# Transposing DMAs from SyncE in place of TensorE transposes in the group bodies of an attention and mixture-of-experts layer

## The chip, the cores and the metric

One core of a Trainium2 chip runs the program. The metric is the device time of one execution in microseconds (us): the median of the runs shown is 1734.41 us.

## The reference

The input x is 2 sequences of 2048 tokens with 512 features. The layer is a normalised linear attention with 16 heads of 32, and behind it a mixture of 8 experts (2 for each token) with a shared expert:

```python
qkv = layernorm(x) @ W_qkv.T
q, k, v = split(qkv)                      # per head, phi = elu + 1 on q and k
out = q * cumsum(k * v) / (q * cumsum(k) + EPS)
x = x + layernorm(out @ W_out.T * HD ** (-0.5))
xn2 = layernorm(x)
probs = softmax(xn2 @ router_weight.T); two best, normalised
moe = sum over e of (silu(gate) * up @ down_proj[e].T) * combine[:, e]
shared = silu(xn2 @ sh_gate_w.T) * (xn2 @ sh_up_w.T) @ sh_down_w.T
x = x + layernorm(moe + sigmoid(xn2 @ shared_gate_w.T) * shared)
```

## The kernel before

The 4096 tokens are 8 groups of 512 (GROUPS, GROUP), each of GT = 4 tiles of 128. The two sequences alternate, so that group n belongs to sequence b = n % 2. All engines run through the same table ORDER of named steps (line 69): group 0 in the cut "first", groups 1 to 6 in a hardware loop of two bodies, group 7 in the cut "last", then a tail. Body n does the attention of group n and, between its steps, the shared expert of group n - 1 in 22 units ("sh", 0 to 21), 11 for each half of its 512 tokens; a unit is 24 matmuls of 256 columns for gate and up, and 6 of 512 columns for down, two units late. Group 0 has no shared expert yet; it splits weights instead. After the tail 71 slots of 128 gathered tokens go through the experts, and a last pass adds and normalises.

Products are made in fp16 pieces: each operand is a high and a low half (for x_p: 512 columns high, 512 low, in one tile of 1024), and `products` (L1055) issues three matmuls, high with high, high with low, low with high.

TensorE needs tokens along the free dimension, so the rows x_p (normalised x) and xn2_p (normalised second input) must be transposed. This is what the change touches:

- "x_split" (ACT L625, DVE L759) writes the high and low half of x_p for group n + 1; semaphore s_xl counts its four tiles.
- "x_T": `transposes` (L1061) makes 32 transposes of 128 by 128 on TensorE into banks 0 to 3; `transposed` copies two banks by ACT (L631) and two by DVE (L766) into xnT_p. Group n + 1's q, k, v ("qkv", 0) read it.
- "xn2" (DVE L752 and L900, ACT L689) makes the rows xn2_p; its float rows xn2_f lie in the same bytes as x_p. s_xn2l counts the low halves. SyncE then stores xn2_p (L457).
- "xn2_T" does the same with xn2_p into xn2T_p, which the next body's router logits ("logits") and its shared-expert units read.

In group 0 the first q, k, v wait for all four low parts of the weight (s_wlo, L739), and the projection "out" for all four attended chunks (s_al). SyncE's queue holds, in the order of the table, the loads for the experts' maxima (L439), the stores of shared outputs (L432), of x2 (L453) and xn2 (L457), and the load of x for group n + 2 (L465).

Of the kernel before, what the change touches and what calls it, by code (L numbers as in the profile page):

```python
# [5 lines left out]
P = 128  # L6
# [111 lines left out]
def build_program(nc, x, w_qkv, w_out, w_gates, w_sh_gate, w_sh_up, w_sh_down, w_gate_up, w_down_main, w_down_tail, out):  # L118
# [21 lines left out]
    with ExitStack() as ctx:  # L140
# [206 lines left out]
        s_xh, s_xl, s_t1, s_t1a, s_t1v = sem("x_hi"), sem("x_lo"), sem("x_T"), sem("x_T_out_act"), sem("x_T_out_dve")  # L347
        s_t2, s_t2a, s_t2v = sem("xn2_T"), sem("xn2_T_out_act"), sem("xn2_T_out_dve")
# [39 lines left out]
        def sync_program(sp):  # L388
# [35 lines left out]

            def body(n, b, i, order):
                for name, k in order:
                    if name == "sh_out":
# [26 lines left out]
                    if name == "xn2":  # L454
                        sp.wait_ge(s_xn2l, n * GT + GT)
                        alone(sp, "sp")
                        sp.dma_start(group_of(xn2_g, b, i), xn2_p[b]).then_inc(s_x2s[b], 16)  # L457
                    if name == "xn2_T":
                        sp.wait_ge(s_x2s[b], i * 32 + 32)
# [138 lines left out]
        def act_program(act):  # L598
# [46 lines left out]
            def body(n, b, i, order):  # L645
                first = isinstance(n, int) and n == 0
                for name, k in order:
# [58 lines left out]
            transposed(0, s_t1, s_t1a, xnT_p)  # L706
# [6 lines left out]
        def vector_program(dve):  # L713
# [76 lines left out]
            transposed(0, s_t1, s_t1v, xnT_p)  # L790
# [40 lines left out]
            def body(n, b, i, order):  # L831
                first = isinstance(n, int) and n == 0
                for name, k in order:
# [53 lines left out]
                    if name == "x_T":  # L887
                        transposed(n + 1, s_t1, s_t1v, xnT_p)
# [7 lines left out]
                    if name == "xn2":  # L896
                        normalize(LN_X2, n, xn2_f, x_in[b], s_xn2)
# [4 lines left out]
                    if name == "xn2_T":  # L902
                        transposed(n, s_t2, s_t2v, xn2T_p)
                        if first:
                            shared_lows(2 * KC, None)
# [146 lines left out]
        def tensor_program(pe):  # L1052
# [28 lines left out]
            def body(n, b, i, order):  # L1081
                first = isinstance(n, int) and n == 0
                for name, k in order:
                    if name == "qkv":
                        s = n * KC + k
                        if k == 0:
                            pe.wait_ge(s_t1a, (n + 1) * (KC // 2))
                            pe.wait_ge(s_t1v, (n + 1) * (KC // 2))
                            if first:
                                pe.wait_ge(s_wlo, SPLIT_QKV)  # L1090
# [11 lines left out]
                    if name == "out":  # L1102
# [3 lines left out]
                        if not first:  # L1106
                            pe.wait_ge(s_idx, n)
# [519 lines left out]
```

## Time and profile before

| | |
|---|---|
| runs of before | 1733.52, 1734.41, 1737.07 us |
| profiled execution | 1739.73 us, span 1738.0 us |
| mean granted clock of TensorE | 0.950 |
| TensorE busy | 1538.1 us (88%) |
| DVE busy | 1068.8 us (61%) |
| ACT busy | 673.9 us (39%) |
| POOL busy | 570.7 us (33%) |
| TensorE's share of the chain that ended last | 72% |

The profile is one execution. A busy time is the sum over the whole span, which has stages with different limits: group 0 until about 172 us, groups 1 to 7 until about 1119 us, the tail until about 1220 us, and the experts and the last pass behind it. The granted clock is a share of 2.4 GHz. Line numbers are those of the kernel before; in the changed kernel the same statements stand some 20 lines lower.

### The profile page before, as it was taken

What the parts mean: (1) busy time and instruction counts of PE and PEld (TensorE: products, weight loads), DVE (VectorE), ACT (ScalarE), POOL (GpSimd) and SP (SyncE); (2) the same over time, 40 slices, a digit from 0 to 9 for tenths busy, and PEclk for the clock granted to TensorE, in tenths of its full rate; (3) what the DMA queues carried; (4) which work ended last, traced back from release to release, by engine and by line L of the source; (5) the groups of instructions that cost most, each with busy time, mean ns of one, the idle gap of its engine ahead of it and who ended that gap; (6) DMA issues with size and microseconds to landing.
All of it is one profiled execution on the core that took longest, in us unless ns stands there. A gap on an engine that the chain in (4) does not pass through costs nothing.

```text
span 1738.0 us, 32127 instructions
## 1 busy us (share of the span) xinstructions
PE 1538.1 (88%) x11161; PEld 999.8 (58%) x11162; DVE 1068.8 (61%) x1916; ACT 673.9 (39%) x1072; POOL 570.7 (33%) x533
## 2 busy tenths in 40 slices
PE   2523999999899999999999999989999999999960
PEld 1212667667566666666766766757566666666640
DVE  6767776775586587486586585665345544434347
ACT  3125533443443443443343443324344444333315
POOL 2232224224132332331421431430234433444427
PEclk8766999999999999999999999989999999999985
DMA  9001102202201301300310211133265456555585
GB/s 365 10 0 69 39 30 55 66 26 61 56 21 42 80 27 42 80 24 24 94 32 24 70 51 55 62 125 113 55 135 126 85 130 157 121 123 124 114 256 202
DMA packets 71456, 146.41 MB, mean 84 GB/s; under 512 B 17968, under 2 KB 17968, under 8 KB 69808
## 3 DMA queue, kind: packets, MB, share of 16 engines
q1 hardware_dynamic: 52416, 103.13, 18.6%
q0 software_dynamic: 18928, 41.76, 11.9%
q8 instruction: 74, 1.21, 0.3%
q14 instruction: 38, 0.31, 0.1%
HBM read 91.32 MB, written 53.54 MB: 83 GB/s over the span
## 4 chain that ended last, share of the span: by engine, by line
PE 72%; DVE 16%; issue 5%; DMA 3%; ACT 2%; POOL 1%; POOLq 0%; DVEq 0%; ACTq 0%; SPq 0%
PE bank L1057 16%; PE bank L1058 16%; PE bank L1059 16%; PE bank L1486 7%; PE bank L1488 7%; PE bank L1487 7%; DVE work L864 2%; DMA work<-xn_rows,tok 2%; DVE work L847 2%; PE bank L1066 2%; PE bank L1496 2%; DVE work L752 1%; PE bank L1524 1%; DVE bn_st L1457 1%; DVE expert_w L770 1%
## 5 line engine op out<-in xcount | busy, mean ns | idle before, releaser
L1057 PE MATMUL bank<-work,expert_w 128*128 128x256 f16 (+1 forms) x1792 | 534.2, 298 | 35.8 <-ACT expert_w L658 17.3
L1058 PE MATMUL bank<-work,expert_w 128*128 128x256 f16 (+1 forms) x1792 | 534.1, 298 | 0.0
L1059 PE MATMUL bank<-work,expert_w 128*128 128x256 f16 (+1 forms) x1792 | 533.5, 298 | 0.0
L1486 PE MATMUL bank<-expert_w,work 128*128 (+1 forms) x781 | 259.5, 332 | 3.4 <-issue 2.2
L1488 PE MATMUL bank<-expert_w,work 128*128 (+1 forms) x781 | 259.1, 332 | 0.0
L1487 PE MATMUL bank<-expert_w,work 128*128 (+1 forms) x781 | 259.0, 332 | 0.0
L1057 PEld LDWEIGHTS bank<-work,expert_w 128*128 128x128 f16 x1792 | 176.3, 98 | 116.2 <-issue 22.7
L1058 PEld LDWEIGHTS bank<-work,expert_w 128*128 128x128 f16 x1792 | 176.2, 98 | 77.7 <-issue 4.5
L1059 PEld LDWEIGHTS bank<-work,expert_w 128*128 128x128 f16 x1792 | 176.4, 98 | 64.5 <-issue 5.2
L1312 POOL DMA_INDIRECT ffn_rows<-work,tok x71 | 113.7, 1602 | 261.5 <-DVE work L1433 217.7
L698 ACT ACTIVATE expert_w<-bank,w_inv 128x256 f32<-128x256 f32 x176 | 82.5, 469 | 191.6 <-PE bank L1059 191.4
L1057 PE MATMUL bank<-expert_w 128*128 128x512 f16 x352 | 133.9, 381 | 19.8 <-DVE expert_w L770 19.2
L770 DVE TENSOR_TENSOR expert_w<-expert_w 128x256 f16<-128x256 f32 x176 | 103.0, 585 | 59.7 <-ACT expert_w L635 58.7
L1059 PE MATMUL bank<-expert_w 128*128 128x512 f16 x352 | 133.9, 380 | 0.0
L1058 PE MATMUL bank<-expert_w 128*128 128x512 f16 x352 | 133.9, 380 | 0.0
L972 DVE SCALAR_TENSOR_TENSOR expert_w<-expert_w,h_scale,bank 128x256 f32<-128x256 f32 x176 | 83.6, 475 | 81.6 <-ACT expert_w L698 81.5
L635 ACT ACTIVATE expert_w<-expert_w 128x256 f16<-128x256 f32 x176 | 72.3, 411 | 120.6 <-DVE expert_w L972 120.6
L545 POOL TENSOR_TENSOR expert_w<-expert_w 128x512 f32<-128x512 f32 x32 | 40.7, 1272 | 217.7 <-ACT expert_w L663 217.7
L864 DVE RECIPROCAL work<-work 128x512 f32<-128x512 f32 x32 | 107.0, 3343 | 4.5 <-POOL work L552 4.5
L1488 PEld LDWEIGHTS bank<-expert_w,work 128*128 128x128 f16 (+1 forms) x781 | 76.5, 98 | 54.5
L1486 PEld LDWEIGHTS bank<-expert_w,work 128*128 128x128 f16 (+1 forms) x781 | 76.7, 98 | 47.4 <-issue 4.5
L557 POOL TENSOR_TENSOR work<-work 128x512 f16<-128x512 f32 x32 | 36.9, 1155 | 198.7 <-ACT work L669 184.6
(200 smaller groups left out, 2413.9 us busy)
## 6 DMA issues: line engine op xcount, KB each, us to landing
expert_w<-w_gate_up_in SPq DMA_DIRECT2D x32, 352.0 KB, 3.1
work<-w_gate_up_in SPq DMA_DIRECT2D x8, 1408.0 KB, 6.7
work<-x_in SPq DMA_DIRECT2D x8, 1024.0 KB, 8.8
x_rows<-work SPq DMA_DIRECT2D x8, 1024.0 KB, 4.4
xn_rows<-work SPq DMA_DIRECT2D x8, 1024.0 KB, 4.9
ffn_rows<-expert_w SPq DMA_DIRECT2D x32, 256.0 KB, 2.1
expert_w<-ffn_rows SPq DMA_DIRECT2D x8, 1024.0 KB, 8.5
expert_w<-w_down_main_in SPq DMA_DIRECT2D x16, 256.0 KB, 2.6
```

Of the source, the lines that this page charges most:

```text
L635: nc.scalar.activation(sh_hp[r][0], sh_h[r], ACT.Copy).then_inc(s_hh, 1)
L698: nc.scalar.activation(sh_act[k % 2], banks[4 + k % 2][:, 0:HALF], ACT.Silu, scale=inv[:, SHG:SHG + 1]).then_inc(s_sg, 1)
L770: nc.vector.tensor_tensor(sh_hp[r][1], sh_h[r], sh_hp[r][0], ALU.subtract).then_inc(s_hl, 1)
L864: nc.vector.reciprocal(sums[r][:, 1, :], sums[r][:, 1, :]).then_inc(s_rec, 1)
L972: nc.vector.scalar_tensor_tensor(sh_h[(odd + k) % 4], sh_act[k % 2], h_scale[:], banks[4 + k % 2][:, HALF:2 * HALF], ALU.mult, ALU.mult).t ...
L1057: nc.tensor.matmul(bank, left[0], right[0], start=first, stop=False)
L1058: nc.tensor.matmul(bank, left[0], right[1], start=False, stop=False)
L1059: return nc.tensor.matmul(bank, left[1], right[0], start=False, stop=last)
L1312: pool.indirect_dma_start(out=ffn_rows, out_offset=bass.IndirectOffsetOnAxis(ap=tok[:, r8, 0:1], axis=0), in_=y_sb[r], in_offset=None, com ...
L1486: nc.tensor.matmul(bank, left[0], right[0], start=first, stop=False)
L1487: nc.tensor.matmul(bank, left[0], right[1], start=False, stop=False)
L1488: return nc.tensor.matmul(bank, left[1], right[0], start=False, stop=last)
```

## The change

The rows are transposed by DMAs with transposition that SyncE issues, one for each tile of 128 rows (8 squares of 128 by 128). The wait, the transposes and the copies of "x_T" and "xn2_T" leave TensorE, ACT and DVE; only group 0's own x is still transposed by TensorE (s_t0). SyncE issues x_T tile by tile as s_xl counts. For xn2_T it issues tiles 0 and 1 at "xn2", and tiles 2 and 3 at "xn2_T", after the last gate/up product that reads these columns of xn2T_p. DVE waits for x_T before it writes xn2_f over x_p. In group 0 the first q, k, v and the projection run chunk by chunk ("kc-major").

```diff
+            def transpose(rows, t, dst, done):
+
+                sp.dma_start(dst.rearrange("p (c n) -> p c n", c=2 * KC)[:, :, t * P:(t + 1) * P], rows[:, t, :],
+                             transpose=True).then_inc(done, 16)
...
+                    if name == "x_T":
+                        for t in range(GT):
+                            sp.wait_ge(s_xl, n * GT + GT + t + 1)
+                            alone(sp, "sp")
+                            transpose(x_p, t, xnT_p, s_t1)
...
                     if name == "xn2":
+                        if not isinstance(n, int) or n:
+                            sp.wait_ge(s_gu, n * UNITS - SHC)
+                            alone(sp, "sp")
+                        for t in range(HT_TILES):
+                            sp.wait_ge(s_xn2l, n * GT + t + 1)
+                            alone(sp, "sp")
+                            transpose(xn2_p[b], t, xn2T_p, s_t2)
                         sp.wait_ge(s_xn2l, n * GT + GT)
                         alone(sp, "sp")
                         sp.dma_start(group_of(xn2_g, b, i), xn2_p[b]).then_inc(s_x2s[b], 16)
                     if name == "xn2_T":
+                        if not isinstance(n, int) or n:
+                            sp.wait_ge(s_gu, n * UNITS)
+                            alone(sp, "sp")
+                        for t in range(HT_TILES, GT):
+                            transpose(xn2_p[b], t, xn2T_p, s_t2)
+                        sp.wait_ge(s_t2, n * 64 + 64)
+                        alone(sp, "sp")
...
-                    if name == "x_T":
-                        transposed(n + 1, s_t1, s_t1a, xnT_p)
-                        if first:
-                            split_shared(5, 2 * KC)
+                    if name == "x_T" and first:
+                        split_shared(5, 2 * KC)
-                    if name == "xn2_T":
-                        transposed(n, s_t2, s_t2a, xn2T_p)
-                        if first:
-                            split_shared(2 * KC, None)
+                    if name == "xn2_T" and first:
+                        split_shared(2 * KC, None)
...
-                    if name == "x_T":
-                        transposed(n + 1, s_t1, s_t1v, xnT_p)
...
                     if name == "xn2":
+                        if not isinstance(n, int) or n < GROUPS - 1:
+                            dve.wait_ge(s_t1, n * 64 + 64)
+                            alone(dve, "dve")
                         normalize(LN_X2, n, xn2_f, x_in[b], s_xn2)
...
                     if name == "qkv":
                         s = n * KC + k
                         if k == 0:
-                            pe.wait_ge(s_t1a, (n + 1) * (KC // 2))
-                            pe.wait_ge(s_t1v, (n + 1) * (KC // 2))
                             if first:
-                                pe.wait_ge(s_wlo, SPLIT_QKV)
+                                pe.wait_ge(s_t0a, KC // 2)
+                                pe.wait_ge(s_t0v, KC // 2)
+                                for kc in range(KC):
+                                    pe.wait_ge(s_wlo, kc + 1)
+                                    for r, made in enumerate((s_q, s_k, s_v)):
+                                        last = products(banks[r][:], [p[:, r * D:r * D + P] for p in qkv_p[kc]],
+                                                        [p[:, kc, :] for p in xnT], kc == 0, kc == KC - 1)
+                                        if kc == KC - 1:
+                                            last.then_inc(made, 1)
+                                continue
                             else:
-                                pe.wait_ge(s_t2a, n * (KC // 2))
-                                pe.wait_ge(s_t2v, n * (KC // 2))
+                                pe.wait_ge(s_t1, n * 64)
...
                     if name == "out":
-                        pe.wait_ge(s_al, n * KC + KC + 2)
                         if first:
                             pe.wait_ge(s_wlo, SPLIT_ATTN)
-                        if not first:
-                            pe.wait_ge(s_idx, n)
+                            pe.wait_ge(s_kv, KC)
+                            for kc in range(KC):
+                                pe.wait_ge(s_al, kc + 1 + 2)
+                                for t in range(GT):
+                                    last = products(banks[t][:], [p[:, kc, t * P:(t + 1) * P] for p in aT],
+                                                    [p[:, kc * D:(kc + 1) * D] for p in wo_p], kc == 0, kc == KC - 1)
+                                    if kc == KC - 1:
+                                        last.then_inc(s_y, 1)
+                            continue
+                        pe.wait_ge(s_al, n * KC + KC + 2)
+                        pe.wait_ge(s_idx, n)
                         for t in range(GT):
                             for kc in range(KC):
                                 last = products(banks[t][:], [p[:, kc, t * P:(t + 1) * P] for p in aT],
                                                 [p[:, kc * D:(kc + 1) * D] for p in wo_p], kc == 0, kc == KC - 1)
                             last.then_inc(s_y, 1)
-                    if name == "x_T":
-                        pe.wait_ge(s_xl, n * GT + 2 * GT)
-                        pe.wait_ge(s_yo, n * GT + GT)
...
-                    if name == "xn2_T":
-                        pe.wait_ge(s_xn2l, n * GT + GT)
...
-                        transposes(xn2_p[b], s_t2)
                     if name == "logits":
-                        pe.wait_ge(s_t2a, n * (KC // 2))
-                        pe.wait_ge(s_t2v, n * (KC // 2))
+                        pe.wait_ge(s_t2, n * 64)
+                        pe.wait_ge(s_yo, n * GT)
```

How the change moves instructions is shown at three places. TensorE at the end of the second looped body, from the last gate/up product's down unit to the next group's q (bank0) and the logits (bank3); bank6 and bank7 take the down products of "sh_end". Before:

```order
L1059 MATMUL bank7<-expert_w 128x512
L1122 ISA [waits xn2_lo]
L1066 MATMUL bank0<-ident16,work 128x128 [waits x_T_out_dve,x_T_out_act]
L1066 MATMUL bank0<-ident16,work 128x128 x7
L1066 MATMUL bank1<-ident16,work 128x128 x8
L1066 MATMUL bank2<-ident16,work 128x128 x8
L1066 MATMUL bank3<-ident16,work 128x128 x8
L1057 MATMUL bank6<-expert_w 128x512 [waits sh_hidden_lo]
...
L1057 MATMUL bank3<-gates_hi,work 128x9 [waits xn2_T_out_dve,xn2_T_out_act]
```

And with the change:

```order
L1078 MATMUL bank7<-expert_w 128x512
L1076 MATMUL bank6<-expert_w 128x512 [waits sh_hidden_lo]
...
L1118 ISA
L1119 REGISTER_ALU [waits x_T]
L1076 MATMUL bank0<-work,expert_w 128x512 [waits projection_out]
...
L1076 MATMUL bank3<-gates_hi,work 128x9 [waits projection_out,xn2_T]
```

The 32 transposes between the down products are gone, q, k, v wait for x_T alone, and the wait for xn2_T has moved behind them, to the logits.

SyncE in the first looped body, from x_T to the load of x (L463 stores x2, L474 stores xn2, L489 loads x). Before, with L453, L457 and L465 for the same:

```order
L453 ISA [waits x2]
L453 DMA x_rows<-work 128x4x512
L457 ISA [waits xn2_lo]
L457 DMA xn_rows<-work 128x4x1024
L459 ISA
L465 ISA [waits x2_stored1,xn2]
L465 DMA work<-x_in 128x4x512
```

With the change, from the last of the four x_T DMAs:

```order
L427 DMA_TRANSPOSE work<-work 128x8x128 [waits x_lo]
L461 REGISTER_ALU
L463 ISA [waits x2]
L463 DMA x_rows<-work 128x4x512
L466 ISA
L469 REGISTER_ALU [waits sh_gate_up]
L427 DMA_TRANSPOSE work<-work 128x8x128 [waits xn2_lo]
L469 REGISTER_ALU
L427 DMA_TRANSPOSE work<-work 128x8x128 [waits xn2_lo]
L474 ISA [waits xn2_lo]
L474 DMA xn_rows<-work 128x4x1024
L427 DMA_TRANSPOSE work<-work 128x8x128 [waits sh_gate_up]
```

Behind these stand one more DMA_TRANSPOSE, the wait for xn2_T and the load L489; the store of xn2 now has two transposing DMAs ahead of it, and the load of x four and a wait.

DVE in the first looped body at "x_T" and "z" (L752 is `normalize`, L770 and L972 are the shared expert's). Before:

```order
L770 TENSOR_TENSOR expert_w<-expert_w 128x256 [waits sh_hidden_hi]
L971 REGISTER_ALU
L972 SCALAR_TENSOR_TENSOR expert_w<-expert_w,h_scale,bank 128x256 [waits sh_silu]
L766 COPY work<-bank 128x2x512 [waits x_T] x2
L752 TENSOR_SCALAR work<-work,mean_var,rstd 128x512 [waits rstd1]
```

With the change, at "xn2", where the wait for x_T now stands:

```order
L990 REGISTER_ALU
L991 SCALAR_TENSOR_TENSOR expert_w<-expert_w,h_scale,bank 128x256 [waits sh_silu]
L916 ISA
L772 TENSOR_SCALAR work<-work,mean_var,rstd 128x512 [waits x_T,rstd2]
L772 TENSOR_SCALAR work<-work,mean_var,rstd 128x512 x3
L921 SCALAR_TENSOR_TENSOR work<-work 128x512 [waits xn2_hi] x4
```

The copies L766 are gone from "x_T", and the first L772 of "xn2" waits for the transposing DMAs.

## Rows read from the trace of the kernel before

**Rows 1.** Busy time in stretches: stretch, its length, us busy (instructions) of each engine, clock.
```profile
core 0: us, PE busy (x) PEld busy (x) DVE busy (x) ACT busy (x) POOL busy (x), PEclk, DMA share, GB/s
302.30:436.80 134.50, 132.98 (x979) 88.33 (x978) 92.04 (x166) 56.00 (x96) 42.42 (x40) 1.00 0.21 52
```

**Rows 2.** Timeline of TensorE in group 1: start, us, engine, line, operation.
```profile
254.64 0.38 PE L1059 MATMUL bank<-expert_w,work 128*128 128x512 f16 x1
...
263.27 0.27 PE L1057 MATMUL bank<-work,expert_w 128*128 128x256 f16 x1
...
271.10 1.95 PE L1066 MATMUL bank<-ident,work 128*128 128x128 f16 x32
272.89 0.27 PE L1057 MATMUL bank<-work,expert_w 128*128 128x256 f16 x1
```

**Rows 3.** TensorE's waits over the span: us in total, times, longest.
```profile
PE bank L1066 <- DVE work L900: 20.1, 1, 20.1
...
PE bank L1057 <- issue: 7.3, 2, 4.9
```

**Rows 4.** DMA issues by line: times, KB each, median us from issue to landing.
```profile
xn_rows<-work SPq DMA_DIRECT2D x8, 1024.0 KB, 4.9
ffn_rows<-expert_w SPq DMA_DIRECT2D x32, 256.0 KB, 2.1
```

**Rows 5.** The chain that ended last, in the experts' stage: start, us, what.
```profile
1285.91 9.01 DMA work<-xn_rows,tok
```

**Rows 6.** Timeline of DVE in group 1; in brackets idle time before, and its releaser.
```profile
264.71 2.50 DVE L759 SCALAR_TENSOR_TENSOR work<-work 128x512 f16<-128x512 f32 x4 [9.53 <-ACT work L625]
...
285.29 1.92 DVE L752 TENSOR_SCALAR work<-work,mean_var,rstd 128x512 f32<-128x512 f32 x4 [0.77 <-POOL rstd L524]
287.12 2.49 DVE L900 SCALAR_TENSOR_TENSOR work<-work 128x512 f16<-128x512 f32 x4
```

**Rows 7.** Timeline of SyncE's DMA issues in group 1.
```profile
290.31 0.40 SPq L457 DMA_DIRECT2D xn_rows<-work  x1
299.24 0.41 SPq L465 DMA_DIRECT2D work<-x_in  x1
```

**Rows 8.** Timeline of ACT in group 1: the last unit's silu.
```profile
299.20 0.47 ACT L698 ACTIVATE expert_w<-bank,w_inv 128x256 f32<-128x256 f32 x1 [2.48 <-PE bank L1059]
```

**Rows 9.** Timeline of DVE in group 0.
```profile
26.84 7.01 DVE L739 SCALAR_TENSOR_TENSOR expert_w<-expert_w,w_scale 128x1536 f16<-128x1536 f32 x4 [0.44 <-ACT expert_w L607]
...
43.16 0.69 DVE L839 SCALAR_TENSOR_TENSOR expert_w<-expert_w 128x512 f32<-128x512 f32 x1 [3.38 <-ACT expert_w L661]
44.44 0.75 DVE L842 SCALAR_TENSOR_TENSOR expert_w<-expert_w,w_inv,bank 128x512 f32<-128x512 f32 x1 [0.59 <-PE bank L1059]
...
127.27 8.06 DVE L739 SCALAR_TENSOR_TENSOR expert_w<-expert_w,w_scale 128x1408 f16<-128x1408 f32 x5
136.55 2.47 DVE L743 BATCH_NORM_STATS2 bn_st<-work 128x6 f32<-128x512 f32 x4 [1.23 <-ACT work L675]
...
139.47 2.46 DVE L759 SCALAR_TENSOR_TENSOR work<-work 128x512 f16<-128x512 f32 x4
...
145.97 3.80 DVE L752 TENSOR_SCALAR work<-work,mean_var,rstd 128x512 f32<-128x512 f32 x4
...
162.73 2.50 DVE L900 SCALAR_TENSOR_TENSOR work<-work 128x512 f16<-128x512 f32 x4
```

**Rows 10.** Timeline of TensorE: starts of group 0's first product, its projection, group 1's logits.
```profile
33.99 0.58 PE L1057 MATMUL bank<-work,expert_w 128*128 128x512 f16 x1 [8.32 <-DVE expert_w L739]
...
122.96 0.61 PE L1057 MATMUL bank<-expert_w,work 128*128 128x512 f16 x1 [31.22 <-POOL work L557]
...
177.45 0.17 PE L1057 MATMUL bank<-gates_hi,work 128*128 128x9 f16 x1
```

**Rows 11.** Timeline of ACT in group 0: the projection read out.
```profile
131.95 1.98 ACT L675 ACTIVATE work<-bank,y_inv 128x512 f32<-128x512 f32 x3
```

**Rows 12.** Timeline of ACT at the end of group 7: the last silu.
```profile
1115.90 0.47 ACT L698 ACTIVATE expert_w<-bank,w_inv 128x256 f32<-128x256 f32 x1 [2.48 <-PE bank L1059]
```

**Rows 13.** Timeline of TensorE at the start of the tail.
```profile
1121.37 0.17 PE L1057 MATMUL bank<-gates_hi,work 128*128 128x9 f16 x1
```

More of the change, by code:

```diff
@@ L346, in build_program @@
         s_xn, s_z, s_x2, s_xn2, s_xn2h, s_xn2l = (sem(k) for k in ("xn", "z", "x2", "xn2", "xn2_hi", "xn2_lo"))
-        s_xh, s_xl, s_t1, s_t1a, s_t1v = sem("x_hi"), sem("x_lo"), sem("x_T"), sem("x_T_out_act"), sem("x_T_out_dve")
-        s_t2, s_t2a, s_t2v = sem("xn2_T"), sem("xn2_T_out_act"), sem("xn2_T_out_dve")
+        s_xh, s_xl, s_t1, s_t2 = sem("x_hi"), sem("x_lo"), sem("x_T"), sem("xn2_T")
+        s_t0, s_t0a, s_t0v = sem("first_x_T"), sem("first_x_T_out_act"), sem("first_x_T_out_dve")
         s_q, s_k, s_v = sem("q"), sem("k"), sem("v")
@@ L705, in act_program @@
             x_split(0, xn[0])
-            transposed(0, s_t1, s_t1a, xnT_p)
+            transposed(0, s_t0, s_t0a, xnT_p)
             act.wait_ge(s_sc, 1)
@@ L789, in vector_program @@
             nc.vector.tensor_scalar(a_scale[:], rp[:, QKV:QKV + 1], A_TOP, None, ALU.mult).then_inc(s_sc, 1)
-            transposed(0, s_t1, s_t1v, xnT_p)
+            transposed(0, s_t0, s_t0v, xnT_p)
             for c in range(KC):
@@ L901, in body @@
                                                            ALU.mult, ALU.subtract).then_inc(s_xn2l, 1)
-                    if name == "xn2_T":
-                        transposed(n, s_t2, s_t2v, xn2T_p)
-                        if first:
-                            shared_lows(2 * KC, None)
+                    if name == "xn2_T" and first:
+                        shared_lows(2 * KC, None)
                     if name == "top":
@@ L1112, in body @@
                             last.then_inc(s_y, 1)
-                    if name == "x_T":
-                        pe.wait_ge(s_xl, n * GT + 2 * GT)
-                        pe.wait_ge(s_yo, n * GT + GT)
-                        transposes(x_p, s_t1)
-                    if name == "xn2_T":
-                        pe.wait_ge(s_xn2l, n * GT + GT)
-                        if isinstance(n, int) and n == GROUPS - 1:
-                            pe.wait_ge(s_yo, n * GT + GT)
-                        else:
-                            pe.wait_ge(s_t1a, (n + 2) * (KC // 2))
-                            pe.wait_ge(s_t1v, (n + 2) * (KC // 2))
-                        transposes(xn2_p[b], s_t2)
                     if name == "logits":
-                        pe.wait_ge(s_t2a, n * (KC // 2))
-                        pe.wait_ge(s_t2v, n * (KC // 2))
+                        pe.wait_ge(s_t2, n * 64)
+                        pe.wait_ge(s_yo, n * GT)
                         for t in range(GT):
@@ L1161, in tensor_program @@
             pe.wait_ge(s_xl, GT)
-            transposes(x_p, s_t1)
+            transposes(x_p, s_t0)
             bodies(pe.Fori, body, body)
```

## The prediction

> **What bounds the kernel now.** I read the stretch table first. A looped group takes 134.5 us, and in it TensorE is busy for 132.98 us at a granted clock of 1.00, that is 2.4 GHz, while DVE, ACT and POOL are busy for 92, 56 and 42 us [rows 1]. So in the loop whatever leaves TensorE's queue shortens the kernel, provided that nothing new makes it wait. The timeline gives the price of what leaves: 32 transposes start at 271.10 and the next matmul at 272.89, so one set takes 1.79 us; 40 matmuls of 512 columns from 254.64 to 263.27 give the pitch of the others, 0.216 us [rows 2]. The list of TensorE's waits shows where this does not hold: 20.1 us for the low half of xn2 (DVE L900), once, which is group 0, and 7.3 us in two waits on nothing visible [rows 3]. Group 0 is paced by DVE, ACT and POOL, so there I follow their chain, not TensorE's work.
>
> **The price that the trace does not hold.** No DMA transposes before. One of the new ones moves 128 rows of 2 KB, 256 KB. Let p be the time from one to the next in SyncE's queue and L the time the last needs to land after its turn. From below: a 256 KB store lands in 2.1 us and a 1 MB one in 4.9, so 768 KB more cost 2.8 us, or 0.9 us for 256 KB [rows 4]. From above: the exposed gather of 128 rows of 2 KB takes 9.0 us [rows 5]. I take p = 2.1, the whole landing of the 256 KB store, because that is the row of the same size, on the same hardware queue, out of SBUF in whole rows; the gather goes through POOL's software queue and ends in rows chosen by index. L is inside that 2.1. Both ends stay for the range.
>
> A rule of the Trainium skill speaks against the change: VectorE: DVE Perf Modes, section The three transpose paths, gives a 128 by 128 square of 2-byte numbers 390 ns on TensorE and 1309 ns by DMA, and advises TensorE where the result may lie in PSUM. By it eight squares would cost an estimated 10.5 us a DMA, above my upper end, and the second rival would hold; here the trace has TensorE at 1.79/32 = 0.056 us a square, and no run yet shows the DMA. The Trainium skill also says the opposite: in Advanced Engine Details and Errata, section X-Bar Transpose (TRN2), such DMAs are as fast as plain ones, which would put p near the lower end.
>
> **Groups 1 to 6.** Each loses two sets on TensorE: 12 x 1.79 = 21.5 us, all on the path [rows 1, 2]. The copies out of PSUM leave ACT and DVE too, at no gain. Three covers must hold.
> - x_T: the first low half is written 0.6 us into DVE's L759 run, at 265.3; the new wait on DVE stands before L752 at 285.29 [rows 6]. Four DMAs have 20 us: they need 8.4, and fail from p = 5. Behind that wait on DVE stand xn2 and then the shared experts' hidden tiles, for which TensorE waits, so a late x_T stalls TensorE within a few units.
> - xn2_T, first half: issued as its rows appear at 287.7 and later [rows 6], ahead of the 1 MB store that was issued at 290.31 [rows 7]; its columns of the buffer are long free. The store is up to 4 us later, and nothing waits for it soon.
> - xn2_T, second half: SyncE now waits for the last gate/up product, done at 299.2 [rows 8]. TensorE then has three down products (18 matmuls) and the next group's first q, k, v (36), 54 x 0.216 = 11.7 us, before the router's logits need it. Two DMAs need 4.2 and fail from p = 5.8. Behind this wait SyncE holds the load of x, now at 299.24 [rows 7], the sh_out stores and the expert loads for the maxima; they slip by some 5 us, and x is read half a group later.
>
> **Group 0.** (a) The first q, k, v start after one low part (26.84 + 7.01/4 = 28.6) instead of four (33.99), 5.4 us sooner [rows 9, 10]. What follows on DVE waits 3.38 us for ACT and 0.59 for TensorE [rows 9], so the chain can gain 4.0 at most; as q, k and v now come out together at the end, I take 3.5. From there to the projection the chain is DVE, POOL and ACT and moves along. (b) The projection began at 122.96, after a wait of 31.2 us for POOL [rows 10]; done chunk by chunk, most of its TensorE time fits into that wait. But ACT starts reading it out at 131.95 behind weight splits [rows 11], and DVE is in its weight parts until 127.27 + 8.06 = 135.33, so y's statistics gain only their idle 1.23 us: 4.7 with (a) [rows 9]. (c) Between the end of x's low halves (139.47 + 2.46 = 141.9) and L752 at 145.97 lie the transposes and copies, 4.0 us, which go [rows 9]. L752 and the chain to xn2's low halves come 8.8 us sooner: the first at 162.73 + 0.6 - 8.8 = 154.5. (d) Now SyncE has four DMAs and the store between them: 154.5 + 4 x 2.1 + 0.4 = 163.3, and 2.8 more for the store's bytes in front of the second pair [rows 4, 9]: 166.1. q, k, v of group 1 no longer wait for xn2_T and are done by then. The logits come at 166.1 instead of 177.45, 11.3 us sooner [rows 10]. But TensorE has idled, and after an idle stretch it ran at the lower level: 36 matmuls took at most 44.44 - 33.99 = 10.4 us instead of 7.8 [rows 9, 10]. That is 2.6 us back, and **8.7 us** are left. At p = 0.9 it would be about 12, at p = 4.5 a loss of 1.
>
> **The end of group 7.** No q, k, v follow to hide the second half. The last gate/up is done at 1115.9 [rows 12] and the logits ran at 1121.37 [rows 13]; two DMAs end at 1115.9 + 4.2 = 1120.1, so 1.3 us are won, and at p = 4.5 3.5 us lost. Take 1.
>
> **Sum:** 21.5 + 8.7 + 1 = 31.2 us. The profiled execution took 1739.7 us, 5.3 above the median of the runs shown; so 1708.5 for it and 1734.4 - 31.2 = **1703 us** for the median.
>
> **Rivals.**
> 1. *Half the gain.* In the loop the shared experts' ACT-DVE chain takes over where TensorE's pause is gone, or p is 3 to 4.5, so that group 0 gives nothing. With only xn2_T's sets won (6 x 1.79 = 10.7) and half of group 0 (4): 1720. Against it: DVE is busy for 92 of 134.5 us and loses copies where TensorE loses transposes [rows 1]. For it: DVE's runs around x_T are long, L752 alone 1.9 to 3.8 us [rows 6, 9].
> 2. *Slower: the transposing DMAs are late.* Place: DVE's wait for x_T and TensorE's for xn2_T; it decides from p = 5. At p = 6, x_T is 4 us late, the first half of xn2_T ends at 291.7 + 12 = 303.7, the second at 315.7, when the logits were due at 299.2 + 11.7 = 310.9: some 9 us a group against 3.6 won, over 7 groups +38, group 0 and the end +7 and +4: 1783. At p = 9 the four of each set take 36 us and the loss is about 30 us a group: beyond 1900. For it: 256-byte pieces that change places between partitions resemble no store here, and 9.0 us is a row. Against it: the store's 2.1. The first of the two rules above points here.
> 3. *Nothing:* TensorE's visible waits grow by what it lost, as with the two unexplained waits of 7.3 us at the loop's back edge [rows 3], which could lengthen when transposes fill the DMA engines there: 1731 to 1738.
>
> **How the numbers follow.** Forecast 0.64 (1695 to 1712), rival 1 0.14 (1712 to 1731), rival 2 0.17 (1740 up), rival 3 0.05. The range 1692 to 1731 holds the first two; it spans p from 0.9 to about 4.3. About 0.2%, 3.5 us, is what a measurement can tell from no change. Faster: 0.64 + 0.14 = 0.78; same 0.05; slower 0.17.
>
> **What would show it.** Right: looped groups near 131 us with TensorE still at 99%; DVE's L772 (the old L752) in xn2 waiting for POOL, not for a DMA; the logits waiting for nothing in groups 2 to 7; in group 1 a wait of the logits for a transposing DMA, near 166 us; DMAs of 2 us in SyncE's queue. Wrong: transposes 5 us apart or more, TensorE idle before the logits of every group, or shared-expert products waiting for DVE after x_T.

## The result, and the profile after

The changed kernel took 1708.30 us (median of 4 runs, 1701.88 to 1711.01) beside 1735.43 us for the kernel before, measured with it (4 runs, 1733.52 to 1737.07): a ratio of 0.9841, 95% interval 0.9818 to 0.9865, or 27.1 us. The profiled execution of the changed kernel took 1701.88 us, its fastest run, so the two profiles lie further apart (1739.73 - 1701.88 = 37.9 us) than the medians.

The loop first. TensorE computes the router's logits once in each body, so the time from one logits to the next is the length of one body. "Way back" is the jump of the hardware loop from the end of its second body to the start of its first. The stretch table for the third such stretch, which holds no way back:

```profile
core 0: us, PE busy (x) PEld busy (x) DVE busy (x) ACT busy (x) POOL busy (x), PEclk, DMA share, GB/s
...
434.30:565.28 130.98, 129.47 (x916) 84.69 (x915) 89.59 (x161) 52.20 (x92) 42.39 (x41) 1.00 0.24 61
```

TensorE is still busy for 99% of it at the granted clock of 1.00 [rows 1], and it is 134.66 - 130.98 = 3.68 us shorter than the same stretch before. The time from logits to logits, each read from TensorE's timeline, shows which stretches repeat. The second and the fourth hold the way back of the hardware loop:

| us from logits to logits | 1 | 2 (way back) | 3 | 4 (way back) | 5 | 6 | 7, to the tail |
|---|---|---|---|---|---|---|---|
| before | 134.99 | 141.66 | 134.66 | 138.79 | 134.66 | 134.54 | 124.62 |
| changed | 132.81 | 136.71 | 130.98 | 135.25 | 130.96 | 130.87 | 124.13 |
| changed, a second profile (experiment 1) | 132.70 | 143.85 | 130.98 | 137.79 | 130.97 | 130.85 | 126.39 |
| before, early scatter (8) | 134.63 | 136.18 | 134.66 | 136.05 | 134.64 | 134.53 | 124.64 |
| changed, early scatter (7) | 132.81 | 133.55 | 131.00 | 135.29 | 130.99 | 130.89 | 124.01 |
| the same with unused transposes (9) | 136.21 | 135.75 | 134.53 | 135.60 | 134.52 | 134.42 | 123.97 |

Group 0 and the ends. Timeline of VectorE in group 0 of the changed kernel; then, in TensorE's, the first product of group 1, its logits and those of the tail:

```profile
27.19 7.00 DVE L759 SCALAR_TENSOR_TENSOR expert_w<-expert_w,w_scale 128x1536 f16<-128x1536 f32 x4 [0.44 <-ACT expert_w L631]
...
131.94 2.46 DVE L763 BATCH_NORM_STATS2 bn_st<-work 128x6 f32<-128x512 f32 x4
...
137.23 3.80 DVE L772 TENSOR_SCALAR work<-work,mean_var,rstd 128x512 f32<-128x512 f32 x4
...
152.15 1.91 DVE L772 TENSOR_SCALAR work<-work,mean_var,rstd 128x512 f32<-128x512 f32 x4 [1.41 <-POOL rstd L548]
153.98 2.49 DVE L921 SCALAR_TENSOR_TENSOR work<-work 128x512 f16<-128x512 f32 x4
```

```profile
143.08 0.60 PE L1076 MATMUL bank<-work,expert_w 128*128 128x512 f16 x1 [20.25 <-DMA work<-work]
...
164.78 0.19 PE L1076 MATMUL bank<-gates_hi,work 128*128 128x9 f16 x1 [11.20 <-DMA work<-work]
...
1086.49 0.18 PE L1076 MATMUL bank<-gates_hi,work 128*128 128x9 f16 x1 [0.67 <-DMA work<-work]
```

Against [rows 9] the weights' low parts start at the same time (27.19 and 26.84), y's statistics come 4.6 us sooner, z (the first L772) 8.7, the low halves of xn2 8.75; the second L772 waits for POOL, not for a DMA. The logits of group 1 come 12.67 us sooner [rows 10] and wait 11.20 us for a transposing DMA.

The DMAs, by issue and in SyncE's timeline of group 1:

```profile
xn_rows<-work SPq DMA_DIRECT2D x8, 1024.0 KB, 7.3
...
work<-work SPq DMA_TRANSPOSE x60, 3.3
```

```profile
275.14 2.66 SPq L427 DMA_TRANSPOSE work<-work  x2
278.08 0.41 SPq L474 DMA_DIRECT2D xn_rows<-work  x1
286.20 2.61 SPq L427 DMA_TRANSPOSE work<-work  x2
294.54 0.41 SPq L489 DMA_DIRECT2D work<-x_in  x1
...
296.62 0.47 SPq L449 DMA_DIRECT2D expert_w<-w_gate_up_in  x1
```

Here L427 issues the transposing DMAs, L474 the store of xn2, L489 the load of x and L449 the load of an "expert piece", a part of an expert's weights whose maximum VectorE measures. Two transposing DMAs occupy the queue for 2.61 us, so the next can follow after 1.3; from issue to landing the median is 3.3. But the load of x (L489), which stands behind the wait for the second half, goes out at 294.54, 8.34 us after that half was issued, where one issue and one landing make 1.3 + 3.3 = 4.6. The store of xn2 takes 7.3 us to land, 4.9 before [rows 4].

### The profile page after: what moved, and what is told of

Same layout as the page of the kernel before. It is cut to its first block, busy times and chain, and to the rows that moved or that the text cites. A ratio compares the mean times of both kernels' runs of the same rounds, so it can differ in the third digit from the quotient of the medians.

```text
span 1700.1 us, 31243 instructions
## 1 busy us (share of the span) xinstructions
PE 1509.6 (89%) x10681; PEld 970.0 (57%) x10682; DVE 1049.5 (62%) x1886; ACT 645.2 (38%) x1042; POOL 570.9 (34%) x533
## 4 chain that ended last, share of the span: by engine, by line
PE 69%; DVE 17%; issue 5%; DMA 4%; ACT 2%; POOL 1%; SPq 1%; POOLq 0%; DVEq 0%; ACTq 0%
PE bank L1076 15%; PE bank L1078 15%; PE bank L1077 15%; PE bank L1508 7%; PE bank L1510 7%; PE bank L1509 7%; DVE work L884 2%; DMA work<-xn_rows,tok 2%; DVE work L867 2%; PE bank L1518 2%; DVE work L772 2%; DVE expert_w L759 1%; PE bank L1546 1%; DVE bn_st L1479 1%; DVE expert_w L790 1%
```

## The experiments

The experiments ran on three chips, each time beside runs of the kernel before, so ratios to before are compared; on one chip ran experiments 2, 4 and 6 and the first of 3, on the next 1, 5 and 7, on the third 8 to 10 and the second of 3. The expectations call the stretches of the table loosely: "group 1" is the first, "groups 2, 4 and 6" the third, fifth and sixth, "group 3" and "groups 3 and 5" those with the way back.

**1. The changed kernel again**, unchanged.

> The changed kernel unchanged, to see which of its stretches repeat from one profiled execution to another. Groups 2, 4 and 6 (logits to logits) should take 130.9 to 131.0 us again. Theory A: the stretches that held the loop's way back (group 3 above all, 136.71 us before, 139.6 to 146.6 in the four kernels that came after) and group 1 (132.81) differ by several us from run to run, and where they are long, the second half of the xn2 transposes landed late, VectorE waited for the expert piece that it measures, and TensorE waited over 3 us for VectorE's low halves. Theory B (those stretches belong to the edits, not to the run): 132.8 and 136.7 again within 0.5 us, and a time near 1702.

Measured: 1715.77 us (1715.36 to 1716.60), ratio 0.9855, interval 0.9839 to 0.9871. Theory A held but for the first stretch, which repeated (132.70 and 132.81 us): the undisturbed stretches repeat to 0.03 us, the second took 143.85 us in place of 136.71. What stretched it, in the timelines of SyncE, VectorE and TensorE, and in the stretch table; the first line of VectorE and of TensorE is the first profile's, for comparison:

```profile
285.78 2.61 SPq L427 DMA_TRANSPOSE work<-work  x2
295.97 0.41 SPq L489 DMA_DIRECT2D work<-x_in  x1
...
298.05 0.38 SPq L449 DMA_DIRECT2D expert_w<-w_gate_up_in  x1
```

```profile
303.31 0.89 DVE L974 TENSOR_REDUCE expert_max<-expert_w 128x704 f32 x1 [0.69 <-DMA expert_w<-w_gate_up_in]
...
305.04 0.89 DVE L974 TENSOR_REDUCE expert_max<-expert_w 128x704 f32 x1 [2.85 <-DMA expert_w<-w_gate_up_in]
...
309.01 0.42 DVE L790 TENSOR_TENSOR expert_w<-expert_w 128x256 f16<-128x256 f32 x1
```

```profile
307.85 0.38 PE L1076 MATMUL bank<-expert_w 128*128 128x512 f16 x1 [1.03 <-DVE expert_w L790]
...
309.58 0.58 PE L1076 MATMUL bank<-expert_w 128*128 128x512 f16 x1 [3.18 <-DVE expert_w L790]
...
431.25 0.61 PE L1076 MATMUL bank<-work,expert_w 128*128 128x512 f16 x1 [6.48 <-issue]
```

```profile
304.00:316.00 12.00, 8.82 (x47) 4.54 (x45) 9.01 (x29) 4.03 (x8) 1.18 (x2) 0.86 0.11 32
...
431.00:439.00 8.00, 7.75 (x27) 3.16 (x28) 0.00 (x0) 2.89 (x4) 0.00 (x0) 0.73 0.78 239
```

In order: SyncE's wait for the second half ended 10.2 us after its issue, at 295.97, and the next expert piece went out at 298.05 in place of 296.62. VectorE, which measures that piece ahead of its top-8 and its low halves, waited 2.85 us for it, 0.69 in the first profile. TensorE waited 3.18 us for a low half, 1.03 in the first profile, and then ran with a mean granted clock of 0.86, that is partly at the lower of its two levels; the same 12 us of the first profile are at 1.00. At the way back TensorE waited 6.48 us for nothing that the profile shows, 3.32 in the first profile, and ran at 0.73 behind it (0.80 in the first). SyncE's wait for the second half ended in the same microsecond, at 431.65, but the one does not release the other: in the one-by-one kernel of experiment 4 TensorE went on at 443.82 and SyncE only at 447.83.

**2. TensorE's 32 transposes given back, unused.**

```diff
+                    if name in ("x_T", "xn2_T") and not isinstance(n, int):
+                        pe.wait_ge(s_yo, n * GT + GT)
+                        for c in range(KC):
+                            for half in range(2):
+                                for t in range(GT):
+                                    nc.tensor.transpose(pair_bank(c)[:, half, t * P:(t + 1) * P], ident16[:], ident16[:])
```

> The changed kernel, with TensorE's 32 transposes given back at both places of groups 1 to 6, of a constant square into banks 0 to 3 that nobody reads; the DMAs still do the work and no engine copies anything. Theory A (the loop's gain is TensorE's own time, about 1.79 us a set): groups 2, 4 and 6 take about 134.6 us from logits to logits in place of 130.97, and the kernel is 12 x 1.79 = 21.5 us slower than the changed one, about 1730 us. Rival B (the gain came from taking the copies from ScalarE and VectorE, and TensorE had slack at these places): the looped groups stay within 1 us of 131 and the kernel within 5 us of 1708.

Measured: 1725.28 us, ratio 0.9913 (0.9897 to 0.9930), 10 to 12.5 us above the changed kernel's two ratios, not 21.5. The undisturbed stretches were 134.54, 134.54 and 134.43 us, just as A said, so B is out. The rest is missing in the stretches with the way back: the first of them took 139.60 us, less than the 143.85 of experiment 1 without the extra work. From the first logits to the tail's this profile is 22.9 us longer than the changed kernel's first one (1108.93 - 164.28 = 944.65 and 921.71 us) and 11.1 longer than experiment 1's (933.53), so with the scatter in its old place the executions differ too much to size the sets; experiment 9 does.

**3. The first group without kc-major.** The q, k, v and out products of group 0 in the order of before:

```diff
-                                for kc in range(KC):
-                                    pe.wait_ge(s_wlo, kc + 1)
...
+                                pe.wait_ge(s_wlo, SPLIT_QKV)
...
-                            pe.wait_ge(s_kv, KC)
...
-                            continue
```

> The changed kernel with the first group's q, k, v and out products in the order of the kernel before; the DMAs stay. Theory A (kc-major is worth 3.5 us at q, k, v and 1.2 us at the out products, and these reach the end of group 0 unchanged): VectorE's first multiplication of k and v starts near 44.4 us in place of 40.76, its y statistics near 136.6 in place of 131.94, the logits of group 1 start near 169.5 in place of 164.78, and the kernel is some 4.7 us slower than the changed one. Rival B (VectorE's and ScalarE's weight splitting takes up the gain before the logits): logits still near 165 and no difference. Rival C (most of group 0's 12.7 us is kc-major): logits near 177.

> The kernel with the early scatter (0.9765 of before), with the first group's q, k, v and out products in the order of the kernel before. Theory A (kc-major is worth 4.7 us, all of it in group 0, and what the same edit cost beyond that with the scatter in its old place, 8 us in all, was late landings): logits of group 1 4.7 to 6 us later than 165.05, the loop's groups as with the early scatter, ratio near 0.9795. Rival B (the 8 us were the edit's): ratio 0.981 or more.

Measured with the scatter in its old place: 1722.04 us, ratio 0.9902 (0.9885 to 0.9919), logits of group 1 at 170.51. With the early scatter of experiment 7: 1704.66 us, 0.9808 (0.9791 to 0.9824), logits at 169.35, 4.30 us later than with kc-major. From there to the tail's logits both took the same: 1088.04 - 169.35 = 918.69 and 1083.59 - 165.05 = 918.54 us. So A's mechanism and size hold in the profile (4.3 for 4.7); the ratios, 0.0047 and 0.0043 worse, say 7 to 8 us, but with about 3 us of uncertainty at either end they can't size it better. So B is not excluded: 0.9808 lies nearer to its 0.981 than to A's 0.9795.

**4. One transposing DMA after the other**, and **5. the expert piece first.** In the one SyncE waits for each landing; in the other it loads the next group's first expert piece ahead of the wait for the second half:

```diff
+                sp.wait_ge(done, n * 64 + 16 * t + 16)
+                alone(sp, "sp")
```

```diff
                         for t in range(HT_TILES, GT):
                             transpose(xn2_p[b], t, xn2T_p, s_t2)
+                        if not isinstance(n, int) or n + 1 < GROUPS:
+                            load_max(n + 1, 0)
                         sp.wait_ge(s_t2, n * 64 + 64)
```

> The changed kernel, but SyncE waits for each transposing DMA to land before it issues the next, so that the time from one to the next is its landing, 3.3 us or more, in place of 1.3. Theory A (in the loop the DMAs lie under TensorE's work and only the last bit shows): x_T in groups 1 to 6 costs nothing; the second half of xn2_T lands 3 to 7 us later than at about 294.5 us in group 1, against logits at 297.59, so groups 1 and 2 lose 0 to 4 us each and the later ones 0 to 1; group 0's logits come some 4 to 5 us later (near 169.5), the tail's 2 to 3; in all 6 to 16 us slower than the changed kernel, 1714 to 1724. Rival B (the price of the DMAs is on the path in every group): each looped group loses all that the sets are longer, over 4 us in each of six, 30 us or more in all. Rival C (cover everywhere, group 0 included): no change.

> The changed kernel with one DMA moved on SyncE: the load of the next group's first expert piece goes ahead of the wait for the second half of the xn2 transposes, in place of behind it and behind the stores of the shared rows. Theory A (a late landing costs time because SyncE stands at that wait, the piece comes late, VectorE's measuring of it stands ahead of its top-8 and low halves, and TensorE waits for these): VectorE waits for no piece at the start of a group, TensorE's waits for VectorE's low halves of 3 us and more go, groups 1 and 3 to 7 are 0 to 5 us shorter where a landing was late, the kernel is 2 to 6 us faster than the changed one on the same chip. Rival B (VectorE's wait is hidden, and TensorE only loses where its own program comes late): no change, within 1 us.

> The kernel in which SyncE waits for each transposing DMA to land, which took 1746 us on a chip where before took 1740, with the same load moved ahead of the second half. Theory A (most of its loss in the loop came through the late piece): TensorE's waits for VectorE's low halves fall from 18.3 us to under 12, its wait for DMAs at the logits of group 2 and of the tail stays, and the ratio to before falls from 1.0035 to about 0.997. Rival B (the loss is the late logits themselves and the loop's way back): the ratio stays at 1.002 to 1.005.

Measured: one by one 1746.11 us, ratio 1.0035 (1.0020 to 1.0051), a loss of over 30 us where A allowed 6 to 16; the size is rival B's, though not its "every group" (the third stretch stayed at 130.99). The second halves of groups 1 to 5 took 14.3, 15.8, 9.6, 11.5 and 9.3 us from their issue to the load of x. With the piece first, the changed kernel took 1709.02 us, 0.9810 (0.9794 to 0.9826), 6.8 us less than experiment 1 on the same chip, and VectorE waits for no piece in the loop any more, as A said; the one-by-one kernel 1729.03 us, 0.9927 (0.9911 to 0.9943). TensorE's waits from 170 us to just past the tail's logits, one by one and then one by one with the piece first:

```profile
PE bank L1078 <- DMA work<-work: 22.9, 3, 11.5
PE bank L1078 <- DVE expert_w L792: 18.3, 14, 3.2
PE bank L1078 <- issue: 11.3, 2, 8.0
```

```profile
PE bank L1083 <- DMA work<-work: 22.8, 3, 11.3
PE bank L1083 <- issue: 11.9, 2, 8.5
PE bank L1083 <- DVE expert_w L797: 9.9, 13, 1.3
```

Only the row on VectorE's low halves fell, by 8.4 us, about as much as the two spans differ (1736.5 and 1728.0 us). That settles the way of one part of the loss: landing, SyncE's wait, piece, VectorE, TensorE. The waits for DMAs and for nothing visible did not fall. The ratios fell by more, 1.0035 - 0.9927 = 0.0108 or some 19 us, past A's 0.997; the profiled execution of the one-by-one kernel was its fastest (1738.21 us), and where the other 10 us lay no trace shows.

**6. A warmer start of group 1.** In group 0 the store of xn2 goes behind all four DMAs, and TensorE starts group 1's q, k, v only with x2's statistics:

```diff
+                        if isinstance(n, int) and n == 0:
+                            for t in range(HT_TILES, GT):
+                                sp.wait_ge(s_xn2l, n * GT + t + 1)
+                                alone(sp, "sp")
+                                transpose(xn2_p[b], t, xn2T_p, s_t2)
                         sp.wait_ge(s_xn2l, n * GT + GT)
...
+                    if name == "xn2_T" and first:
+                        pe.wait_ge(s_ag[LN_X2], 1)
```

> The changed kernel with two things moved in group 0 alone: the store of the xn2 rows goes behind all four transposing DMAs, and TensorE starts group 1's first q, k, v products only when the first statistics of x2 are done (about 150.5 us, in place of 143.08), so that they end shortly before the logits instead of 11.2 us before them. Theory A (the second half of the transposes stood 1.7 us and more behind the store, and the logits and the first shared products ran at the lower clock because TensorE had rested): second half issued near 157.2 in place of 158.04 to 159.3 and landed near 162, logits of group 1 near 162 in place of 164.78 and at clock 1.0, the shared products 4 to 4.5 us sooner, the kernel 3 to 5 us faster than the changed one, about 1704. Rival B (VectorE's splitting of the shared weights, done at 162.9, is what ends group 0 in truth): logits sooner but the shared products at most 2 us sooner, gain 1 to 2 us. Rival C (the start that is put off makes the q, k, v products of group 1 the bound): logits at 165 or later, no gain.

Measured: 1716.33 us, ratio 0.9859 (0.9842 to 0.9875), no gain. The logits came at 162.34, as A said, and it ended there: VectorE in the changed kernel (first line) and in this one, and TensorE in this one,

```profile
171.56 0.89 DVE L974 TENSOR_REDUCE expert_max<-expert_w 128x704 f32 x1 [0.38 <-DMA expert_w<-w_gate_up_in]
...
171.68 0.89 DVE L979 TENSOR_REDUCE expert_max<-expert_w 128x704 f32 x1 [2.51 <-DMA expert_w<-w_gate_up_in]
...
175.76 0.42 DVE L795 TENSOR_TENSOR expert_w<-expert_w 128x256 f16<-128x256 f32 x1
```

```profile
162.34 0.18 PE L1081 MATMUL bank<-gates_hi,work 128*128 128x9 f16 x1 [1.13 <-DMA work<-work]
...
176.33 0.58 PE L1081 MATMUL bank<-expert_w 128*128 128x512 f16 x1 [4.30 <-DVE expert_w L795]
```

The first low half stood at 175.63 in the changed kernel and at 175.76 here: the piece that VectorE measures comes at the same time in both, and takes the whole gain.

**7. The scatter sooner.** GpSimd's scatter of the token lists, 1024 entries of 8 bytes a group, goes from between x2's statistics and the second half to before the out products:

```diff
-         ("qkv", 3), ("sh", 9), "x_norm", ("sh", 10), ("div", 3), ("sh", 11), ("sh", 12), ("sh_out", 0),
+         ("qkv", 3), ("sh", 9), "x_norm", ("sh", 10), ("div", 3), "scatter", ("sh", 11), ("sh", 12), ("sh_out", 0),
...
-         ("sh", 17), "xn2", ("sh", 18), "scatter", ("sh", 19), ("sh", 20), ("sh", 21), "sh_last", "xn2_T", "sh_end", ("sh_out", 1)]
+         ("sh", 17), "xn2", ("sh", 18), ("sh", 19), ("sh", 20), ("sh", 21), "sh_last", "xn2_T", "sh_end", ("sh_out", 1)]
```

> The changed kernel with GpSimd's scatter of the token lists moved from between the statistics of x2 and the second half of the transposes to before the out products, some 35 us sooner, so that its small DMAs do not run beside the transposing ones. Theory C (the transposing DMAs land in 5 to 8 us in place of 3.3 because the scatter's packets run on the same engines): they land in 3.3 to 3.8 us everywhere, and packets of over 0.6 us go from those stretches. Theory D (the scatter has nothing to do with it): second halves still land in 5 to 10 us at the ends of groups 1 and 2. The time: within 4 us of the changed kernel either way.

Measured: 1700.97 us (1698.70 to 1701.51), ratio 0.9765 (0.9748 to 0.9782), 14.8 us less than experiment 1 on the same chip; I had expected 4 at most. SyncE and TensorE:

```profile
286.46 2.60 SPq L427 DMA_TRANSPOSE work<-work  x2
291.35 0.41 SPq L489 DMA_DIRECT2D work<-x_in  x1
...
293.44 0.59 SPq L449 DMA_DIRECT2D expert_w<-w_gate_up_in  x1
```

```profile
423.64 0.39 PE L1076 MATMUL bank<-work,expert_w 128*128 128x512 f16 x1 [2.50 <-issue]
```

TensorE's wait for nothing visible from 170 us on, in experiment 1 and here:

```profile
PE bank L1076 <- issue: 10.4, 2, 6.5
...
PE bank L1076 <- issue: 5.1, 2, 2.5
```

From the issue of the second half to the load of x, groups 1 to 5 took 10.2, 10.7, 6.4, 7.9 and 6.4 us in experiment 1, and 4.9, 6.5, 4.9, 6.6 and 4.6 here. Theory C holds for three of the five, which are at 4.6 to 4.9, one issue and one landing; the two before the way back stay at 6.5, so something else is left there. The slow packets that C named went with the scatter. In the 22 us from its first DMA, groups 1 to 6 of experiment 1 have 89, 66, 38, 15, 11 and 38 packets of over 0.6 us on the hardware queue; in the same 22 us of the body, now without the scatter, there are 4, 7, 3, 6, 10 and 6. At the scatter's new place there are 71 and 41 in groups 1 and 2, none there before, and at most 3 in groups 3 to 6.

The size of the gain needs care: the changed kernel's first profile, the fastest of its four runs, is only 3.2 us longer from the first logits to the tail's (921.71 and 918.54 us). What the early scatter takes away is mostly what slower executions lose.

**8. The same scatter in the kernel before.**

> The kernel before, with TensorE's transposes, and GpSimd's scatter moved to before the out products as in the run that took the changed kernel to 0.9765 of before. Theory A (the scatter's DMAs also slowed the kernel before, at the loop's way back, where group 3 took 141.66 us against 134.66): group 3 falls to 137 or 138 us, and the kernel is 3 to 6 us faster than before, ratio near 0.997. Rival B (they hurt only transposing DMAs): ratio 1.000 within 0.001. Rival C (the scatter's place is worth the same 15 us in both kernels): ratio near 0.992.

Measured: 1730.32 us, ratio 0.9952 (0.9937 to 0.9968), 8.4 us faster: more than A's 3 to 6 us and less than C's 15, with the ratio nearer to A's 0.997 than to C's 0.992. TensorE's waits from 170 us to just past the tail's logits:

```profile
PE bank L1057 <- DVE expert_w L770: 10.4, 13, 1.1
PE bank L1057 <- issue: 2.9, 2, 1.5
```

The wait for nothing visible was 7.3 us before [rows 3] and is 2.9; the two stretches with the way back are 5.48 and 2.74 us shorter, the others agree within 0.4. So the scatter's place cost the kernel before some 8 us, at the way back, and the changed kernel 13 to 15 (0.9841 and 0.9855 beside 0.9765).

**9. Early scatter with the unused transposes.**

> The kernel with the early scatter (0.9765 of before), and TensorE's 32 unused transposes given back at both places of groups 1 to 6. Theory A (TensorE's own time of the transposes is worth 12 x 1.79 = 21.5 us once no DMA lands late): ratio near 0.9888, groups 2, 4 and 6 near 134.55 us, group 1 near 136.4 and groups 3 and 5 near 137.1 and 138.9. Rival B (as with the scatter in its old place, where the same transposes cost only some 10 us): ratio 0.982 to 0.984.

Measured: 1715.73 us, ratio 0.9870 (0.9854 to 0.9885): (0.9870 - 0.9765) x 1739 = 18 us, and in the profiles 935.00 - 918.54 = 16.5 us from the first to the last logits. Four stretches rose by 3.4 to 3.5 us (2 x 1.77); the second only by 2.2 and the fourth by 0.3. TensorE's wait for nothing visible:

```profile
PE bank L1076 <- issue: 2.2, 2, 1.2
```

It was 5.1 us without them. A's price of a set stands, but two of twelve sets and more lie beside that wait.

The single DMA packets of the traces show what that wait goes with. There are 28 such waits in the 14 profiles, two in each. Around each of them, from 2.0 us before TensorE stops to 2.7 us after, a load of 16 KB of the kind "instruction" begins. In 23 of the 28, TensorE goes on 1.6 to 2.1 us after that load has ended (in experiment 7, 421.80 and 423.64 us); in the other five, all at the first way back with the scatter in its old place, 2.3 to 4.5 us after it. In this experiment the load begins 1.5 to 1.8 us before TensorE stops, and the waits are the shortest. So TensorE probably waits for instructions there, and a wait is long where their load comes late; no run varied that load alone, so the cause is not shown.

**10. All three moves.** Early scatter, piece first, and the store of group 0 behind the four DMAs.

> The changed kernel with the scatter before the out products, the load of the next group's first expert piece ahead of the wait for the transposes, and in group 0 the store of the xn2 rows behind all four transposing DMAs. Theory A (the three costs are apart): logits of group 1 near 162.4 in place of 164.8, no wait of VectorE for an expert piece at the start of a group, ratio to before 0.974 to 0.976, 1 to 4 us faster than with the scatter alone (0.9765). Rival B (with the scatter gone from there the landings are short and the load was in time already; the store's 2.4 us end in the wait for the shared weights): 0.976 to 0.977.

Measured: 1697.69 us (1697.28 to 1701.69), ratio 0.9769 (0.9754 to 0.9785), the same as with the scatter alone. Rival B: with short landings the piece was in time already. The early scatter alone is 2.35% faster than before and 0.9% faster than the changed kernel of experiment 1.

## Why the prediction was right, and where it missed

- **The set on TensorE, 1.79 us:** 3.68 us a stretch measured for 3.58, and 1.77 a set in experiment 9. "All on the path" was too much: at the two ways back the time went into a wait that was already there, so with the early scatter the twelve sets are worth 16.5 to 18 us, not 21.5.
- **p and L:** p was 1.3 us, not 2.1. "L is inside that 2.1" failed: the landing took 3.3 at the median and, in the loop, up to 9.7 (experiment 1). Of the Trainium skill's two rules, that in Advanced Engine Details and Errata, section X-Bar Transpose (TRN2), came nearer: 1.3 us for 256 KB in the queue lies between the 0.9 and 2.1 from the plain stores, though the landing is 1.2 us longer than that of the plain store. The Trainium skill's price in VectorE: DVE Perf Modes, section The three transpose paths, 1309 ns a square, is about the time of eight squares here.
- **Covers in the loop:** those of x_T and of the first half held. For the second half I looked at the logits, which in fact waited for nothing in the bodies between the first and the tail. The step that failed is the sentence on what SyncE holds behind the new wait, "they slip by some 5 us", which names the expert loads and costs them at nothing: I followed the load of x and not the expert piece, on which VectorE waited 2.85 us and TensorE 3.18 in experiment 1; with the piece moved ahead of that wait the kernel took 6.8 us less (experiment 5).
- **Group 0:** (a) 4.6 in all with (b), predicted 4.7; (c) 8.75 for 8.8; (d) logits at 164.78 for 166.1, since p was shorter by 0.8, though the last DMA took 4.64 us to land. The first stretch gained 2.18 us and not 3.68, so what I called the slow restart cost about 1.5 us, not 2.6 (the granted clock was 0.80 over the 10 us behind the logits, 1.00 before). So 12.67 - 1.5 = 11.2 us net, 8.7 predicted.
- **The end:** +0.5 us in one profile (124.62 to 124.13), -1.8 in the other; predicted +1, with the 4.2 us for two DMAs too short: they took 4.4 and 6.5.
- **The sum:** 31.2 predicted; 27.1 and 25.7 us measured. With the early scatter in both kernels the change is worth 0.9765 / 0.9952 = 0.9812, some 33 us: more in group 0, less at the ways back. The total came near partly by luck: group 0's excess and the losses from late landings, neither of them forecast, pulled against each other.
- **Rivals:** Rival 2 did not come, but experiment 4 shows that its threshold was set by the wrong cover: with second halves of 9 to 16 us, where it allowed 11.7, the loss reached over 30 us, of which some 19 went when the piece no longer stood behind SyncE's wait. Rival 3's place, the two waits at the way back, was 5.9 us in the changed kernel's first profile and 10.4 in experiment 1, against 7.3; with the early scatter in both kernels it is 5.1 against 2.9, so the change does lengthen it, by some 2 us. Rival 1 did not come: no stretch inside the loop lost its gain but those with a way back.

What stays open: why the scatter's small DMAs slow the others, why the landings before the way back stay at 6.5 us without them, and whether it is the load of instructions that TensorE waits for there.

## What to carry to other kernels

When work goes from TensorE to a DMA queue, price three things apart: the issue, the landing, and every transfer that stands behind the new wait, followed through to the engine that TensorE waits for. Look at what else the DMA engines carry at that moment before putting transfers with a deadline there; moving one neighbour was worth about half of what the change itself was. And read a gain from the stretches that repeat to a hundredth, then look in the others for where it was given back.

## What the runs showed of the hardware that was not expected

- A transposing DMA of 128 rows of 2 KB between two places in SBUF holds its queue for 1.3 us and lands in 3.0 to 3.2 us alone (x_T in experiment 4), 3.3 at the median of the changed kernel, but with the scatter of 1024 entries of 8 bytes shortly ahead of it the second half took up to 10.7 us to be done (4.6 to 6.6 with the scatter some 32 us sooner). The store of 1 MB next to it took 7.3 us in place of 4.9, and 4.8 with the scatter sooner; the stores of shared outputs, which then lay nearer to the scatter, went from 2.1 to 4.3.
- A rest of TensorE of some 3 us in the middle of a busy group was followed by the lower clock (mean 0.86 over 12 us, 0.73 over 8 us behind a rest of 6.5), so such a wait can cost more than its own length. Behind the two rests of 2.5 us in experiment 7 it was 1.00 once and 0.79 once.
